# The key-table terms of a relative-position attention: from 32 window products to one skewed table product, through DRAM

## The chip, the cores and the metric

The kernel runs on one core of one Trainium2 chip. The metric is the device time of one execution in microseconds (us); lower is better. Engines are named as the profile names them: PE (TensorE matmul), PEld (its weight loads), DVE (VectorE), ACT (ScalarE), POOL (GpSimd) and SP (SyncE, which here only issues DMAs).

## The reference

Eight sequences of 256 tokens pass through an embedding, one attention block and one feed-forward block, at model width 192, with 12 heads of 64. What the change touches is the key side of the relative-position term:

```python
q, k, v = (qkv[0], qkv[1], qkv[2])                      # [8, 12, 256, 64] each
attn = einsum('bhqd,bhkd->bhqk', q, k) * scale
iv, ih = _rel_indices(n, 14)                            # [256, 256]; token 0 has index 0
r_p_k = tab_kv[iv] + tab_kh[ih]                         # tables of 30 rows of 64
attn = attn + einsum('bhqd,qkd->bhqk', q, r_p_k) * scale
attn = softmax(attn)
out = einsum('bhqk,bhkd->bhqd', attn, v)
r_p_v = tab_vv[iv] + tab_vh[ih]
out = out + einsum('bhqk,qkd->bhqd', attn, r_p_v)
```

Tokens 1 to 255 form a grid of 17 rows and 15 columns. `iv` depends only on the difference of two tokens' rows, `ih` only on the difference of their columns.

## The kernel before

**The score operand.** For each head, Q holds 96 partitions: 64 of the scaled query, 17 with the query's product with the vertical table at each of the 17 key rows, and 15 with the horizontal one at each of the 15 key columns. K holds the 64 key values and, below, a fixed 0/1 matrix `key_hot` that says in which row and column a key lies. One f32 product of depth 96 (L910) then gives query times key plus both table terms. The change is in how partitions 64 and up of Q are made. Q and K each have two buffers, for the even and the odd sequence ("batch" from here on).

**Steps.** `plan` spreads the work of one batch over 12 steps, one head a step. In step s all engines work on head s: PE its scores, DVE the maximum, ACT the exponentials; two steps later POOL's scaled probabilities are transposed on PE (`turn_p`), three steps later comes the product with V (`values`). POOL's `scale` of head h (L443) runs during step h+1. Beside this, each step gets tiles of side work, each in one of four PSUM banks: the front of the next batch (`x`, `k`, `q`, `a`, `b`, `v`), and the tail of the one before (`c0`, `r1`, `c1`, `o`). PE fills a tile (`fill`), ACT or DVE moves it out (`evacuate`). Tile `a` is the vertical table, 17 products of 90 columns in four tiles; tile `b` the horizontal one, 15 products of 102 columns in three. They stand in steps 4 to 7:

```python
    front(4, ("a", 0), ("a", 1))
    front(5, ("a", 2), ("a", 3))
    front(6, ("b", 0), ("b", 1))
    front(7, ("b", 2))
    front(8, ("v", 0), ("v", 1))
```

Each of these 32 products takes the queries of one grid row (or column) and a window of the table (`key_window`, of `key_rel_sb`). `c` and `r` tiles are the value tables of the tail (PE L944, DVE L567), `o` the output projection (PE L1010, DVE L539).

**Getting into Q.** Two heads share a product: pairs of heads lie at partitions 0 to 63 and 64 to 127 of `q_pair` and `k_pair`, and the results of `a` and `b` are staged in `k_pair`, whose keys have left by then. SP copies them into Q: `place_front` issues two DMAs of k, two of q, two of `a` and two of `b` for each batch (L378, L382). The first scores of a batch wait for all of them (`front_dma`, `k_sent`; L906, L907). SP issues one DMA after the other and waits for their data in between.

**Queues.** Each engine runs its instructions in the order written, so a wait holds all that stands behind it on that engine. POOL has `scale` and one `add_bias` for each batch; batches 1 to 6 are a loop, two batches a turn. At the start POOL also splits weights, and `val_sb` (L429).

Of the kernel before, what the change touches and what calls it, by code (L numbers as in the profile page):

```python
# [136 lines left out]
def build(nc, tok, etab, pe, qkw, proj_w, proj_b, key_rel, key_t0, val_rel, val_t0, key_hot, val_hot,  # L137
          ident_in, w1_in, b1_in, w2_in, out):
    with ExitStack() as ctx:
# [3 lines left out]
        def sem(name):  # L143
            return ctx.enter_context(nc.semaphore(name))
# [37 lines left out]
        a_stage, b_stage = k_pair[0:64], k_pair[64:128]  # L182
        Q = [sb(f"Q{p}", [AUG, H, S]) for p in range(2)]
# [30 lines left out]

        gT = [t[:, :, :] for t in (q_pair, k_pair)]
# [10 lines left out]
        zeroed = sem("zeroed")  # L226
# [27 lines left out]
        front_dma = sem("front_dma")  # L254
# [86 lines left out]
        def _(sp):  # L341
# [13 lines left out]
            sp.dma_start(K[0][DH:AUG, :, :], key_hot.unsqueeze(1).to_broadcast([REL, H, S])).then_inc(ld_hot, 16)  # L355
# [809 lines left out]
```

## Time and profile before

| | |
|---|---|
| median of 3 runs | 585.9 us (584.95 to 588.47) |
| the profiled execution | 586.24 us |
| its span, first to last instruction | 584.4 us |
| PE, ACT, DVE, POOL busy | 92%, 66%, 62%, 23% of the span |
| start until the first scores | 50.84 us |
| one batch of the middle | 58 us |

A line of the profile's page names engine, line of the kernel, operation and tiles; busy is the time in which the engine had something to do. An f32 product stands in the trace as two matmul instructions. Times in the stretches below are from the span's start. The batch of the middle that is read in detail begins its step 2 at 229.65 us. Step 4 begins at 239.20, step 5 at 245.00 (244.99), step 6 at 250.25, step 7 at 256.27, step 8 at 260.55 and step 9 at 266.29.

### The profile page before, as it was taken

How to read it: one execution, taken by the hardware profiler on the slowest of the kernel's cores; microseconds unless marked ns; L12 is line 12 of the kernel's file. 1: busy time of each engine (PE TensorE's matmuls, PEld its weight loads, DVE VectorE, ACT ScalarE, POOL GpSimd, SP SyncE). 2: the span in 40 equal slices, each digit the busy share in tenths (PEclk: the TensorE clock that was granted, in tenths of full speed). 3: DMA queues.
4: the chain of work that ended last, by engine and by line, in shares of the span. 5: the costliest groups of instructions: out<-in, count | busy, mean ns of one | idle time of the engine just before them, and what ended most of it. 6: DMA issues, size and time to landing. Idle time of an engine off the chain costs nothing.

```text
span 584.4 us, 11075 instructions
## 1 busy us (share of the span) xinstructions
PE 539.4 (92%) x3776; PEld 512.7 (88%) x3776; DVE 362.9 (62%) x872; ACT 383.9 (66%) x1020; POOL 133.0 (23%) x129
## 2 busy tenths in 40 slices
PE   4986998999989998999899989998999888889997
PEld 4985998899989997999899889998998777779996
DVE  5503347866776677667766876687668997742220
ACT  3453777777687767776877677768776876634331
POOL 5530222221232113211322132213222354000000
PEclk9956998999999999999999999999999998869999
DMA  9862411050105010500050005000501100000001
GB/s 232 218 113 48 82 39 17 2 109 14 15 2 109 16 15 4 109 15 13 1 109 20 11 4 109 16 13 1 109 22 33 70 2 1 1 1 28 17 24 41
DMA packets 27859, 26.34 MB, mean 45 GB/s; under 512 B 6269, under 2 KB 26564, under 8 KB 27588
## 3 DMA queue, kind: packets, MB, share of 16 engines
q1 hardware_dynamic: 27658, 25.53, 19.5%
q8 instruction: 34, 0.56, 0.4%
q14 instruction: 23, 0.19, 0.1%
q10 hardware_dynamic: 144, 0.07, 0.1%
HBM read 8.29 MB, written 2.36 MB: 18 GB/s over the span
## 4 chain that ended last, share of the span: by engine, by line
issue 48%; PE 21%; POOL 13%; DVE 7%; SPq 4%; DMA 3%; ACT 2%; POOLq 1%; ACTq 0%; DVEq 0%
POOL P L443 12%; PE bank L897 6%; PE bank L1067 5%; DVE OT L567 3%; DMA K<-k_pair 2%; PE bank L1010 2%; PE bank L992 2%; SPq L352 1%; PE bank L910 1%; DVE negmax L748 1%; PE bank L920 1%; POOL h_sb L437 1%; PE bank L983 1%; SPq L347 1%; DMA K<-in_key_hot 1%
## 5 line engine op out<-in xcount | busy, mean ns | idle before, releaser
L443 POOL TENSOR_TENSOR P<-P,rden 128x512 f32<-128x512 f32 x96 | 99.8, 1040 | 344.7 <-DVE rden L753 344.7
L567 DVE TENSOR_TENSOR OT<-bank,OT 64x225 f32<-64x225 f32 (+2 forms) x224 | 102.2, 456 | 51.3 <-PE bank L944 47.1
L910 PE MATMUL bank<-K,Q 96*128 96x256 f32 x384 | 104.1, 394 | 7.7 <-DMA K<-in_key_hot 4.1
L609 ACT ACTIVATE PT_hi<-bank 128x512 fp32r<-128x512 f32 x96 | 57.3, 597 | 68.6 <-PE bank L920 68.5
L600 ACT ACTIVATE P<-bank,negmax 128x256 f32<-128x256 f32 x192 | 88.4, 465 | 15.1 <-DVE negmax L748 13.9
L748 DVE TENSOR_REDUCE negmax<-bank 128x2 f32<-128x512 f32 x96 | 66.2, 690 | 28.8 <-PE bank L910 26.2
L910 PEld LDWEIGHTS bank<-K,Q 96*128 96x128 f32 x384 | 68.8, 196 | 13.5 <-issue 8.1
L617 ACT ACTIVATE WT<-bank 32x256 fp32r<-32x256 f32 x192 | 72.1, 376 | 11.0 <-PE bank L935 1.3
L920 PE MATMUL bank<-ident,P 128*128 128x128 f32 x384 | 59.7, 278 | 10.6 <-POOL P L443 10.6
L920 PEld LDWEIGHTS bank<-ident,P 128*128 128x128 f32 x384 | 47.1, 142 | 25.2 <-POOL P L443 17.2
L134 DVE TENSOR_TENSOR PT_lo<-bank,PT_hi 128x512 fp32r<-128x512 f32 x96 | 64.9, 676 | 5.4 <-ACT PT_hi L609 5.1
L494 ACT ACTIVATE k_pair<-bank 128x512 f32<-128x512 f32 (+4 forms) x96 | 55.6, 598 | 15.8 <-PE bank L992 6.2
L933 PE MATMUL bank<-PT_hi,V_hi 128*96 128x256 f32 x192 | 62.2, 324 | 0.2 <-issue 0.2
L897 PE MATMUL bank<-x_hi,wa_hi 128*128 128x256 f32 x192 | 54.9, 295 | 7.8 <-DVE x_lo L134 7.8
L944 PE MATMUL bank<-WT,val_sb 96*64 96x90 f32 (+1 forms) x528 | 57.2, 258 | 1.2 <-DVE OT L567 1.0
L934 PE MATMUL bank<-PT_hi,V_lo 128*64 128x256 f32 x192 | 54.5, 284 | 0.0
L935 PE MATMUL bank<-PT_lo,V_hi 128*96 128x256 f32 x192 | 54.4, 283 | 0.0
L897 PE MATMUL bank<-x_hi,wa_lo 128*128 128x256 f32 x192 | 52.4, 284 | 0.0
L944 PEld LDWEIGHTS bank<-WT,val_sb 96*64 96x64 f32 x528 | 49.3, 148 | 2.0 <-DVE OT L567 1.7
L992 PE MATMUL bank<-q_pair,key_rel_sb 128*128 128x102 f32 x240 | 46.2, 360 | 2.3 <-ACT k_pair L494 2.3
L983 PE MATMUL bank<-q_pair,key_rel_sb 128*128 128x90 f32 x272 | 46.1, 338 | 0.8 <-ACT q_pair L494 0.8
L897 PEld LDWEIGHTS bank<-x_hi,wa_hi 128*128 128x128 f32 x192 | 37.1, 193 | 9.9 <-issue 9.9
(92 smaller groups left out, 976.7 us busy)
## 6 DMA issues: line engine op xcount, KB each, us to landing
K<-k_pair SPq DMA_DIRECT2D x16, 384.0 KB, 5.5
Q<-q_pair SPq DMA_DIRECT2D x16, 384.0 KB
Q<-k_pair SPq DMA_DIRECT2D x16, 102.0 KB
out<-OT SPq DMA_DIRECT2D x8, 192.0 KB, 1.9
Q<-k_pair SPq DMA_DIRECT2D x16, 90.0 KB
K<-in_val_rel SPq DMA_DIRECT2D x3, 264.0 KB, 6.7
K<-in_qkw SPq DMA_DIRECT2D x2, 384.0 KB, 6.6
K<-in_qkw SPq DMA_DIRECT2D x4, 192.0 KB, 6.5
```

The lines of the kernel that those rows point to most:

```text
L134: return eng.tensor_tensor(low, whole, high.bitcast(F32), ALU.subtract)
L443: pool.tensor_tensor(P[h % 3][:], P[h % 3][:], rden[:, h % 4, :].unsqueeze(2).to_broadcast([128, TC, S]), ALU.mult).then_inc(probs_scaled, 1)
L567: ins = eng.tensor_tensor(dst, src, dst, ALU.add)
L600: ins = act.activation(P[h % 3][:, t, :], score_bank[h % 2][:, t * S:t * S + S], ACT.Exp, bias=negmax[:, h % 4, t:t + 1], accum_out=den[:, ...
L617: ins = act.activation(WT[h // HALF][r0:r0 + REL, h % HALF, :], u_bank[DH:AUG, 0:S], ACT.Copy)
L748: dve.tensor_reduce(negmax[:, h % 4, :], score_bank[h % 2][:, :].rearrange("p (t s) -> p t s", t=TC), AX.X, ALU.max, negate=True).then_inc ...
L897: ins = mm(out_t, *((x, wt) if x_stays else (wt, x)), start=(n == 0), stop=(n == len(terms) - 1))
L910: ins = mm(score_bank[h % 2][:, t * S:t * S + S], Q[b.par][:, h, t * 128:t * 128 + 128], K[b.par][0:AUG, h, :], start=True, stop=True)
L920: ins = pe_.transpose(pt_bank[:, k * S + t * 128:k * S + t * 128 + 128], P[h % 3][:, t, k * 128:k * 128 + 128], ident[:])
L933: mm(U[0:AUG], V_hi[p][:, k, h, :], PT_hi[h % 2][:, k, :], start=(k == 0), stop=False)
L944: return mm(out_t, val_sb[:, g * DH:g * DH + DH], by_query(WT[f])[:, queries, :], start=True, stop=True)
L992: ins = mm(G[:, m * CN:m * CN + CN], key_window(ROWS + g), by_query(q_pair)[:, 1 + g:S:SIDE, :], start=True, stop=True)
```

## The change

The products of a query with all offsets of both tables are now taken at once. `tab_k` holds, for each head of a pair, 29 columns of horizontal and 33 of vertical offsets (62 of 64), block-diagonal, so one product of 256 columns gives all of them for two heads: six products for each batch (tile `a`, now three tiles of two). What a query needs of them is a window that slides with its row (or column). That skew is made by addresses: ACT writes the results with one grid row's queries together (`rows_first`, in `k_pair`), SP writes that to DRAM (`row_dram`), and reads it back with a step that grows by one table row for each grid row. Vertical: twelve DMAs, one for each head, go from DRAM straight into partitions 64 to 81 of Q, in runs of 15 values (60 bytes). Horizontal: POOL first reorders to `cols_first` (in `q_pair`), SP writes this to DRAM too, two DMAs read it back skewed into staging rows 96 to 111, and POOL copies them into Q (`place`), one copy for the even heads and one for the odd. Token 0 has a small tile `z` that DVE moves.

Of each batch's DMAs the four k and q ones remain; four of `a` and `b` become two writes and fourteen reads. The `v` tiles of step 8 are now in steps 6 and 7. The operand is 112 deep. POOL's loop is written out. At the start POOL clears partitions 64 to 95 of both Q buffers. `key_rel` and its two loads, and a memset, are gone.

```diff
-    front(5, ("a", 2), ("a", 3))
+    front(5, ("a", 2), ("z", 0))
     tail(5, ("r1", 3), ("c1", 0))
-    front(6, ("b", 0), ("b", 1))
     tail(6, ("c1", 1))
+    front(6, ("v", 0))
     tail(7, ("c1", 2))
-    front(7, ("b", 2))
+    front(7, ("v", 1))
     tail(8, ("o", 0))
-    front(8, ("v", 0), ("v", 1))
...
-            sp.wait_ge(zeroed, 1)
-            for e in range(2):
-                r = slice(64 * e, 64 * e + 64)
-                sp.dma_start(key_rel_sb[r, 0:NGRP + 2, 32 * e:32 * e + 32], key_rel).then_inc(ld_rel, 16)
-                sp.dma_start(key_t0_sb[r, :], key_t0).then_inc(ld_rel, 16)
+            sp.dma_start(tab_k_sb[:], tab_k).then_inc(ld_rel, 16)
+            sp.dma_start(tab_0_sb[:], tab_0).then_inc(ld_rel, 16)
+            sp.dma_start(key_t0_sb[:], key_t0).then_inc(ld_rel, 16)
...
+            def skewed(dram, first_row, rows, pair=None):
+
+                row, groups = PAIRS * (S - 1), SIDE if pair is None else ROWS
+                n = row // groups
+                if pair is None:
+                    return bass.AP(dram, first_row * row, [[row, rows], [row + n, groups], [1, n]])
+                return bass.AP(dram, first_row * row + SIDE * pair, [[row, rows], [row + n, groups], [1, SIDE]])
...
+                sp.wait_ge(moved["a"], b.at(TILES["a"], TILES["a"]))
+                sp.dma_start(row_dram.ap(), by_row).then_inc(row_sent, 16)
+                sp.wait_ge(col_ready, b.at(1, 1))
+                sp.dma_start(col_dram.ap()[0:3 * DH // 2], by_col[0:3 * DH // 2]).then_inc(col_sent, 16)
+                sp.wait_ge(row_sent, b.at(16, 16))
+                if b.k == 0:
+                    sp.wait_ge(q_zeroed, 1)
+                for h in range(H):
+                    sp.dma_start(Q[b.par][DH:DH + ROWS + 1, h, 1:S].rearrange("p (a c) -> p a c", c=SIDE),
+                                 skewed(row_dram, DH * (h % 2) + 2 * SIDE - 1, ROWS + 1, h // 2)).then_inc(av_in, 16)
+                sp.wait_ge(col_sent, b.at(16, 16))
+                for e in range(2):
+                    sp.dma_start(rel_stage[e][KROWS - SIDE - 1:KROWS].rearrange("p (c f) -> p c f", c=SIDE),
+                                 skewed(col_dram, DH * e, SIDE + 1)).then_inc(ah_in[e], 16)
...
+                if h == 0:
+                    pool.wait_ge(rel_placed, PLACES * (b.k + 1))
+                elif b.exists(1) and PLACE_AT < h <= PLACE_AT + PLACES:
+                    pool.wait_ge(rel_placed, PLACES * (b.k + 1) + h - PLACE_AT)
...
+            def columns_first(b):
+
+                pool.wait_ge(moved["a"], b.at(TILES["a"], TILES["a"]))
+                pool.wait_ge(filled["z"], b.at(1, 1))
+                pool.wait_ge(q_sent, b.at(32, 32))
+                pool.tensor_copy(cols_first.rearrange("p c r a -> p a r c"), rows_first).then_inc(col_ready, 1)
+
+            def place(b, n):
...
+                pool.wait_ge(ah_in[n], b.at(16, 16))
+                r = slice(KROWS - SIDE - 1, KROWS)
+                ins = pool.tensor_copy(dst[r].rearrange("p r (a c) -> p c r a", c=SIDE),
+                                       rel_stage[n][r].rearrange("p (c r a) -> p c r a", r=PAIRS, a=ROWS))
+                ins.then_inc(rel_placed, 1)
...
+                    if h == 5 and b.exists(1):
+                        columns_first(b.after(1))
+                    if PLACE_AT <= h < PLACE_AT + PLACES and b.exists(1):
+                        place(b.after(1), h - PLACE_AT)
...
+            for p in range(2):
+                ins = pool.memset(Q[p][DH:3 * DH // 2, :, :], 0.0)
+            ins.then_inc(q_zeroed, 1)
+            pool.wait_ge(q_zeroed, 1)
+            columns_first(Batch(0))
+            for n in range(PLACES):
+                place(Batch(0), n)
...
-                ins = copy(b_stage[:, :, 1:S].rearrange("p r (a c) -> p r c a", c=SIDE)[:, :, g[0]:g[0] + CPT, :],
-                           G[0:64, 0:CPT * CN].rearrange("p (c a r) -> p r c a", c=CPT, r=PAIRS))
+                ins = copy(rows_first[:, :, 2 * j:2 * j + 2, :].rearrange("p a r c -> p r a c"),
+                           G[:, :].rearrange("p (r s) -> p r s", r=2)[:, :, 1:S].rearrange("p r (a c) -> p r a c", c=SIDE))
...
-                    pe_.wait_ge(front_dma, b.at(16 * FRONT_DMAS, 16 * FRONT_DMAS))
+                    pe_.wait_ge(q_sent, b.at(32, 32))
+                    pe_.wait_ge(moved["z"], b.at(1, 1))
+                    pe_.wait_ge(rel_placed, b.at(PLACES, PLACES))
+                    pe_.wait_ge(av_in, b.at(16 * H, 16 * H))
...
-                    for m, g in enumerate(R_TILES[j]):
-                        ins = mm(G[:, m * RN:m * RN + RN], key_window(g),
-                                 by_query(q_pair)[:, 1 + SIDE * g:1 + SIDE * g + SIDE, :], start=True, stop=True)
+                    for r in range(2):
+                        ins = mm(G[:, r * S:r * S + S], tab_k_sb[:], q_pair[:, 2 * j + r, :], start=True, stop=True)
```

In the orders below, before's lines are those of the profile and the changed kernel's are its own.

On PE, in a batch of the middle, step 6 from its last product with V, up to the scores of step 7; before (`key_rel_sb` is the table, L944 the tail's `c1` tile, L910 the scores):

```order
L935 MATMUL bank<-PT_lo,V_hi 96x256
L129 REGISTER_ALU
L992 MATMUL bank<-q_pair,key_rel_sb 128x102 x5
L129 REGISTER_ALU
L992 MATMUL bank<-q_pair,key_rel_sb 128x102 x5
L944 MATMUL bank<-WT,val_sb 64x102 x5
L129 REGISTER_ALU
L910 MATMUL bank<-K,Q 128x256 x2
```

The same place now (L1007 is the `c1` tile, L957 the first `v` tile, L973 the scores):

```order
L998 MATMUL bank<-PT_lo,V_hi 96x256
L1007 MATMUL bank<-WT,val_sb 64x102 x5
L957 MATMUL bank<-wa_hi,x_hi 128x384
L957 MATMUL bank<-wa_hi,x_lo 128x384
L957 MATMUL bank<-wa_lo,x_hi 128x384
L957 MATMUL bank<-wb_hi,x_hi 128x384
L957 MATMUL bank<-wb_lo,x_hi 128x384
L129 REGISTER_ALU
L973 MATMUL bank<-K,Q 128x256 x2
```

Ten products of the table are gone there, and a `v` tile, which came two steps later, stands behind the `c1` tile.

On POOL, one batch now, from `add_bias` on (L476 is `scale`, L484 `columns_first`, L496 `place`); before, the same stretch was `add_bias` and then nothing but ten `scale`:

```order
L466 TENSOR_TENSOR h_sb<-h_sb,pb_sb 128x384 [waits hn_ready]
L476 TENSOR_TENSOR P<-P,rden 128x512 [waits rden_ready] x4
L484 COPY q_pair<-k_pair 128x17x6x15 [waits q_sent,filled_z,moved_a]
L476 TENSOR_TENSOR P<-P,rden 128x512 [waits rden_ready] x3
L496 COPY Q<-k_pair 16x15x6x17 [waits ah_in0,probs_scaled]
L476 TENSOR_TENSOR P<-P,rden 128x512 [waits rel_placed,rden_ready]
L496 COPY Q<-q_pair 16x15x6x17 [waits ah_in1,probs_scaled]
L476 TENSOR_TENSOR P<-P,rden 128x512 [waits rel_placed,rden_ready]
```

The copy to `cols_first` stands between the scales of heads 5 and 6, the two copies into Q behind those of heads 8 and 9, and each waits for a DMA with the next `scale` behind it.

On SP, one batch, before (17 partitions are `a`, 15 are `b`):

```order
L378 DMA K<-k_pair 64x6x256 x2
L378 DMA Q<-q_pair 64x6x256 x2
L382 DMA Q<-k_pair 17x6x256 x2
L382 DMA Q<-k_pair 15x6x256 x2
L378 DMA K<-k_pair 64x6x256 x2
```

Now:

```order
L398 DMA Q<-q_pair 64x6x256 [waits moved_q]
L398 DMA Q<-q_pair 64x6x256
L400 DMA rel_by_row<-k_pair 128x1530 [waits moved_a]
L402 DMA rel_by_col<-q_pair 96x1530 [waits col_ready]
L407 DMA Q<-rel_by_row 18x17x15 [waits row_sent]
L407 DMA Q<-rel_by_row 18x17x15 x11
L411 DMA k_pair<-rel_by_col 16x15x102 [waits col_sent]
L411 DMA q_pair<-rel_by_col 16x15x102
L395 DMA K<-k_pair 64x6x256 [waits k_ready,scores_ready]
```

Both horizontal reads stand behind all twelve vertical ones, and these behind the write that waits for POOL.

## Rows read from the trace of the kernel before

**Rows 1.** The page: busy time of the engines.

```profile
PE 539.4 (92%) x3776; PEld 512.7 (88%) x3776; DVE 362.9 (62%) x872; ACT 383.9 (66%) x1020; POOL 133.0 (23%) x129
```

**Rows 2.** Steps 4, 6, 8: us, PE, PEld, DVE, ACT, POOL busy; clock, DMA.

```profile
239.20:245.00 5.80, 5.80 (x48) 5.65 (x46) 2.84 (x7) 4.13 (x12) 1.04 (x1) 1.00 0.83 173
...
250.25:256.27 6.02, 6.02 (x42) 5.85 (x40) 3.40 (x9) 4.13 (x11) 1.04 (x1) 1.00 0.05 17
...
260.55:266.29 5.74, 5.74 (x38) 5.58 (x38) 3.29 (x7) 3.92 (x11) 1.04 (x1) 1.00 0.25 36
```

**Rows 3.** The table's products alone (PE, PEld, POOL), `a` and then `b` tiles.

```profile
238.80:250.00 11.20, 5.98 (x38) 5.85 (x38) 0.00 (x0) 1.00 0.48 102
250.00:262.00 12.00, 5.64 (x30) 5.20 (x30) 0.00 (x0) 1.00 0.05 17
```

**Rows 4.** PE from step 8 to the next batch: start, us, instruction.

```profile
260.55 1.04 PE L910 MATMUL bank<-K,Q 96*128 96x256 f32 x4
261.43 0.60 PE L920 MATMUL bank<-ident,P 128*128 128x128 f32 x4
...
262.57 2.11 PE L1010 MATMUL bank<-pw_sb,OT 128*128 128x192 f32 x12
264.39 0.47 PE L897 MATMUL bank<-wa_hi,x_hi 128*128 128x384 f32 x1
...
266.29 1.03 PE L910 MATMUL bank<-K,Q 96*128 96x256 f32 x4
...
277.19 1.11 PE L910 MATMUL bank<-K,Q 96*128 96x256 f32 x4
```

**Rows 5.** Side work by shape, five batches: busy, mean ns, idle before.

```profile
L567 DVE TENSOR_TENSOR OT<-bank,OT 64x255 f32<-64x255 f32 x62 | 37.1, 599 | 15.3 <-PE bank L944 14.0
L134 DVE TENSOR_TENSOR V_lo<-bank,V_hi 128x384 fp32r<-128x384 f32 x20 | 10.7, 555 | 5.7 <-ACT V_hi L494 5.6
L533 DVE TENSOR_TENSOR bank<-bank,val_t0s 1x384 f32<-1x384 f32 x10 | 5.5, 549 | 2.0 <-PE bank L897 2.0
...
L494 ACT ACTIVATE k_pair<-bank 64x510 f32<-64x510 f32 x15 | 15.6, 1041 | 2.2 <-PE bank L992 2.1
...
L494 ACT ACTIVATE k_pair<-bank 64x450 f32<-64x450 f32 x15 | 8.0, 536 | 2.5 <-PE bank L983 2.5
```

**Rows 6.** POOL: one scale, and groups by shape.

```profile
252.92 1.04 POOL L443 TENSOR_TENSOR P<-P,rden 128x512 f32<-128x512 f32 x1 [4.38 <-DVE rden L753]
...
L412 POOL MEMSET key_rel_sb<- 128x2240 f32 x1 | 2.0, 1964 | 0.0
L423 POOL CAST V_hi<-P 128x384 fp32r<-128x384 f32 x4 | 1.9, 506 | 0.1
```

**Rows 7.** DMAs: issue time on SP (ns, least, median, most); KB, us to landing.

```profile
L382 SPq DMA_DIRECT2D Q<-k_pair x32: 725/908/1622, 37.8 to 436.8; - x32
...
L378 SPq DMA_DIRECT2D K<-k_pair x16: 629/647/698, 23.9 to 409.6; - x16
...
K<-k_pair SPq DMA_DIRECT2D x16, 384.0 KB, 5.5
...
out<-OT SPq DMA_DIRECT2D x8, 192.0 KB, 1.9
```

**Rows 8.** Packets from 14 to 15 us; and a window while `a` is copied.

```profile
DMA packets 1492, 0.20 MB, mean 205 GB/s; under 512 B 1487, under 2 KB 1487, under 8 KB 1492
...
252.00:262.00 10.00, 10.00 (x69) 9.67 (x68) 6.43 (x13) 8.30 (x19) 2.08 (x2) 1.00 0.06 20
```

**Rows 9.** The start, in order of time: start, us, instruction, idle before.

```profile
8.07 6.91 SPq L352 DMA_DIRECT2D key_t_sb<-in_key_t  x1
...
33.83 4.65 POOL L134 TENSOR_TENSOR val_sb<-K,val_sb 32x2112 fp32r<-32x2112 f32 x1 [10.21 <-ACT val_sb L642]
...
35.93 1.86 ACT L494 ACTIVATE k_pair<-bank 64x450 f32<-64x450 f32 x6 [0.73 <-DMA K<-k_pair]
...
50.84 2.05 PE L910 MATMUL bank<-K,Q 96*128 96x256 f32 x4 [4.10 <-DMA K<-in_key_hot]
```

More of the change, by code:

```diff
@@ L26 @@
 AUG = DH + REL
+KROWS = 3 * DH // 2 + SIDE + 1
 NGRP = ROWS + SIDE
@@ L253, in build @@
         v0_added = sem("v0_added")
-        front_dma = sem("front_dma")
+        q_sent = sem("q_sent")
+        row_sent = sem("row_sent")
+        col_ready = sem("col_ready")
+        col_sent = sem("col_sent")
+        av_in = sem("av_in")
+        q_zeroed = sem("q_zeroed")
+        ah_in = [sem(f"ah_in{e}") for e in range(2)]
+        rel_placed = sem("rel_placed")
         k_sent = sem("k_sent")
@@ new lines, in place_front @@
+            def place_front(b):
+                k, e0 = b.k, DH // 2
+                wait(sp, scores_ready, b.at(H, -H))
+                sp.wait_ge(k_ready, b.at(1, 1))
+                for e in range(2):
+                    sp.dma_start(K[b.par][0:DH, e::2, :], k_pair[64 * e:64 * e + 64, :, :]).then_inc(k_sent, 16)
+                sp.wait_ge(moved["q"], b.at(TILES["q"], TILES["q"]))
+                for e in range(2):
+                    sp.dma_start(Q[b.par][0:DH, e::2, :], q_pair[64 * e:64 * e + 64, :, :]).then_inc(q_sent, 16)
+                sp.wait_ge(moved["a"], b.at(TILES["a"], TILES["a"]))
[9 more added lines that the diff above has]
+                sp.wait_ge(col_sent, b.at(16, 16))
+                for e in range(2):
+                    sp.dma_start(rel_stage[e][KROWS - SIDE - 1:KROWS].rearrange("p (c f) -> p c f", c=SIDE),
+                                 skewed(col_dram, DH * e, SIDE + 1)).then_inc(ah_in[e], 16)
@@ L463, in _ @@
             add_bias(Batch(0))
-            batch(Batch(0))
-            with pool.Fori(0, (B - 2) // 2) as i:
-                batch(Batch(1, i))
-                batch(Batch(2, i))
+            pool.wait_ge(emb_full, B)
+            pool.wait_ge(bias_added, 1)
+            for p in range(2):
[5 more added lines that the diff above has]
+                place(Batch(0), n)
+            for k in range(B - 1):
+                batch(Batch(k))
             for h in range(H):
@@ L501, in evacuate @@
             if j == 0 and kind in ("q", "k"):
-                wait(eng, front_dma, b.at(16 * FRONT_DMAS))
+                wait(eng, rel_placed, b.at(PLACES))
             if j == 0 and kind == "a":
@@ L1122 @@
     pe = np.stack([np.sin(angle), np.cos(angle)], axis=-1).reshape(S, D).astype(np.float32)
-    key_rel = np.zeros((NGRP + 2, REL, DH), np.float32)
-    key_rel[:ROWS, :ROWS] = rel_windows(a["tab_kv"], ROWS)
-    key_rel[ROWS:NGRP, :SIDE] = rel_windows(a["tab_kh"], SIDE)
-    key_rel[NGRP, :ROWS] = a["tab_kv"][0]
-    key_rel[NGRP + 1, :SIDE] = a["tab_kh"][0]
+    offset = np.concatenate([SIDE - 1 - np.arange(2 * SIDE - 1), ROWS - 1 - np.arange(2 * ROWS - 1)])
+    table = np.where(np.arange(offset.size)[:, None] < 2 * SIDE - 1, a["tab_kh"][np.clip(offset, -MAX_REL, MAX_REL) + MAX_REL + 1],
+                     a["tab_kv"][np.clip(offset, -MAX_REL, MAX_REL) + MAX_REL + 1])
+    tab_k = np.zeros((2, DH, 2, DH), np.float32)
+    tab_0 = np.zeros((2, DH, 2, 2 * DH), np.float32)
+    for e in range(2):
+        tab_k[e, :, e, :offset.size] = table.T
+        tab_0[e, :, e, DH:DH + ROWS] = a["tab_kv"][0][:, None]
+        tab_0[e, :, e, KROWS - SIDE - 1:KROWS - 1] = a["tab_kh"][0][:, None]
     val_rel = np.zeros((NGRP + 1, REL, DH), np.float32)
```

94 lines of the change are left out of this document (42 added, 52 removed).

## The prediction

> **What bounds the kernel now.** I read the page first: PE has work 92% of the span, the next engine 66% [rows 1]. A share over the whole span doesn't say who binds where the change works, so I then cut out steps 4, 6 and 8 of one batch: PE is busy for the whole of each (5.80 of 5.80, 6.02 of 6.02, 5.74 of 5.74), at granted clock 1.00, its upper level (2.4 GHz), while DVE and ACT are busy 2.8 to 4.1 us [rows 2]. In these steps PE is the bound, and what leaves it is time won until another engine, or the way of the table terms into Q, is later. The start is another stage: PE waits there, and its first scores come at 50.84 us [rows 9].
>
> **1. PE: table products.** They keep PE busy 5.98 us in the `a` tiles and 5.64 in the `b` tiles of a batch [rows 3]. Four instructions of 256 columns (a head's two score products) take 0.88 us from start to start (260.55 to 261.43), though 1.04 are shown as busy [rows 4]; so busy time overlaps the follower by about 0.16, and more at the narrow shapes: I take 0.2 for each of the four blocks. Now there are six products of 256 columns, 6 x 0.44 = 2.6, and two of 6 columns, of which the same number stood in the 5.98: 0.4, an estimate from 5.98 / 38 instructions x 4 = 0.6, less overlap. Sum 3.0. Gain: 11.6 - 0.8 - 3.0 = **7.8 us a batch**, 2.5 of them in steps 4 and 5, 5.3 in 6 and 7. The `v` tiles only move. Seven of eight fronts run beside heads (batch 0's runs at the start, where PE waits anyway). If nothing else were late: 7 x 7.8 = 55 us.
>
> **2. DVE in steps 6 and 7.** PE's own work for a head is 2.02 us (260.55 to 262.57), a `v` tile (264.39 to 266.29)/2 = 0.95 [rows 4]; with a `c1` tile (0.45, an estimate from its 5 products of 102 columns) step 6 would be 3.4 us on PE. DVE has 3.40 busy in step 6 now, of which one `c` tile is 2 x 0.60 [rows 2, 5]: 2.2 for the head. In steps 6 and 7 it now also gets a `v` tile each, 0.55 + 0.56 [rows 5]: 2.2 + 1.2 + 1.1 = 4.5. That is 1.1 more than PE, twice, and PE can run ahead only as far as two score banks let it. Between 0 (the lead covers it) and 2.5 (with tile `z`) a batch; I take 2.0, since the other steps around are as tight. ACT loses work: seven moves of 0.54 and 1.04 us [rows 5] become three. No term.
>
> **3. The way into Q.** This is the new chain, and the next batch's first scores wait for its end. Before, step 6 began at 250.25 and those scores at 277.19: 26.94 us [rows 4] (step starts stand with the table of times). PE's and DVE's own work would now fit in 26.9 - 5.3 + 2.0 = **23.6**. From the start of step 6 the chain is:
> - POOL ends head 5's scale at 252.92 + 1.04, so 3.71 after the step's start [rows 6];
> - `columns_first`, d;
> - SP issues the column write, 0.65 (nearest: the k copies, 0.63 to 0.70 [rows 7]). The row write was issued earlier; 783 KB, where two k copies of 384 KB land 5.5 us after issue, puts it at about the same 7 us, so I don't add it;
> - twelve vertical reads, 12 i;
> - the horizontal read: issue 0.65 and landing L behind it. 192 KB land in 1.9 from issue [rows 7], so L = 1.3 to 2.3; 1.6;
> - `place`, d; head 9's scale, 1.04; `place`, d.
>
> Together 6.05 + 3d + 12i + L. The second `place` then holds head 10's scale behind it, and PE's transposes wait for that.
>
> d: POOL's copy of 384 values takes 506 ns, 1.32 a value [rows 6]; 1530 values make 2.0 us. But these copies write with a stride. On ACT, 510 values written at a stride of 15 take 1041 ns where 450 at stride 1 take 536 [rows 5]: 1.71 times as long a value, 3.45 us. Bounds 2.0 and 3.45; I take 2.7, the middle, since the factor is of another engine.
>
> The Trainium skill ("SBUF — State Buffer", Door 1: The DMA port swizzle) says that SBUF is accessed in 16-byte lines and each access that crosses to a new line pays. By this the ACT row is no peculiarity of ACT, d would be at the upper end, 3.45, the chain 2.2 us longer a batch and the sum 18 us worse, with the start: rival C.
>
> i: the k copies (64 partitions) take 0.63 to 0.70, those of 15 and 17 partitions 0.73 to 1.62, median 0.91 [rows 7]. The new ones have 18 partitions and 306 runs of 60 bytes. Bounds 0.63 and 0.91 (the tail beyond is a rival); I take 0.75. The data must keep up: 1492 small packets moved in 1 us over 16 queues, 10.7 ns each in a queue [rows 8]. 12 x 306 = 3672 packets are 2.5 us over 16 queues and 39 over one; over four, 9.8, still about the issue time. A 17-partition copy used a single queue (share 0.06, one sixteenth [rows 8]), so 18 are not sure to use many; I take "four or more", and the rest goes to the rival.
>
> The Trainium skill ("DMA: Bandwidth & Descriptors", Why a DMA increments its semaphore by 16 and not by 1) says that the number of queues is the largest number up to 16 that divides both sides' outermost size: 1 for 17, which the share of 0.06 agrees with, and 9 for 18. By that the packets take 4.4 us and the issue time binds, as I have it.
>
> Central: 6.05 + 8.1 + 9.0 + 1.6 = **24.75 us**, which is over 23.6, so the chain and not PE ends the batch. A batch gains 2.5 + 26.94 - 24.75 = 4.7 us; seven, **33 us**. Low: 6.05 + 6.0 + 7.6 + 1.3 = 20.9, hidden, DVE binds, 2.5 + 26.94 - 23.6 = 5.8 a batch, 41 us (55 if DVE's 2.0 vanish too). High: 6.05 + 10.35 + 10.9 + 2.3 = 29.6, a batch gains -0.2, nothing.
>
> **4. The start.** Batch 0 has no heads to hide its chain. For it: SP loses the two loads of `key_rel`, behind the first of which it stood 6.91 us, so later loads and the k copy land earlier; ACT's move of `a`, which that copy released at 35.93, comes between 26.9 (an estimate: when its products begin) and 35.9, I take 31. POOL's `val_sb` (33.83, 4.65 long [rows 9]) moves with it to 29 to 33.7; `add_bias` 1.0; two memsets of 3072 values at 1964/2240 ns [rows 6], 5.4: 40.1. Then d, 0.65, 12i, 0.65 + L and two d: 40.1 + 2.7 + 0.65 + 9.0 + 2.25 + 5.4 = 60.1, **9.3 us later** than 50.84. Bounds: 5.4 (d, i and L low) and 19 (all high, loads no earlier: +4.9).
>
> **Sum.** 586.2 - 33 + 9.3 = 562.5: **563 us**. The profiled execution (586.24) and the median (585.9) differ by 0.3, so this is for both.
>
> **Rivals.**
> *A, PE keeps the bound.* d and i are at their lower ends, the chain hides, and 5.8 to 7.8 us a batch are won: 586 - 41 + 5.4 = 550, or 586 - 55 + 5.4 = 537. For it: PE's full steps, and the cheap issue of k copies. Against: the three POOL copies and twelve issues stand one behind the other.
> *B, SP's queue binds, and it is slower.* Mechanism: the horizontal reads stand behind the twelve vertical ones, so a dearer issue (or few queues) goes wholly into the chain, and POOL waits in `place` with two scales behind it. At 12i + the rest, the gain is eaten when seven batches win no more than the start costs, 1.5 us each with the start at 11: a chain of 27.9, i = 1.01 at d = 2.7. Rows reach 1.62. At i = 1.18: 6.05 + 8.1 + 14.2 + 1.6 = 29.9, -0.5 a batch, start 14.5: 586 + 3.5 + 14.5 = 604. Against: the median of odd shapes is 0.91.
> *C, strided copies at the upper end*, with i = 0.75: chain 27.0, 2.4 a batch, 17 us, start 11.6: 581. No change that shows.
>
> **Chances.** Forecast (550 to 578) 0.45; A 0.20 (537 to 550); C and its neighbours 0.12 (within 1%, 580 to 592, about what a measurement of this kernel can tell from no change); B 0.23, with few queues (0.05) in it. Faster by over 1% is the forecast and A: 0.65; same 0.12; slower 0.23. The range leaves out half of A's lower end and the worst of B: 542 to 604.
>
> **What would show it.** Per step: table products on PE fall from 11.6 to 3 us a batch (1). DVE has no idle time in steps 6 and 7, PE some (2). POOL's copies of 1530 values last 2.0 to 3.5 us; SP issues the vertical reads every 0.65 to 0.9 us; in `place` POOL waits for `ah_in` by a microsecond or two and PE's first scores of a batch for POOL (3). First scores at 56 to 64 us (4). It is wrong if SP's issues take over 1 us each, if the packets and not the issues set the pace, or if PE falls to the lower clock level in waits between batches: in none of rows 2 is it below 1.00.

## The result and the profile after

The changed kernel takes 555.31 us (median of 4 runs, 554.04 to 556.72) against 586.18 before (4 runs, 584.95 to 588.47): the ratio is 0.9465, 95% interval 0.9432 to 0.9499. The profiled execution took 555.15 us, its span is 553.4. The forecast was 563.

The page, busy time of the engines; it answers to [rows 1]:

```profile
PE 478.3 (86%) x3360; PEld 444.4 (80%) x3360; DVE 365.1 (66%) x888; ACT 354.2 (64%) x972; POOL 206.4 (37%) x154
```

PE lost 61.1 us of work, 7.6 for each of eight batches, and the kernel 31.1 us of time. To see where the rest went, I cut the span at the first scores of each batch: 50.84, 103.83, 160.91, ... 451.18 before, and 60.40, 107.53, 161.24, ... 421.26 after. The start got 9.56 us longer; batch 0 (its scores to those of batch 1) 5.86 shorter, batch 1 3.37, the five batches from there 30.25, or 6.05 each, and what follows 451.18 or 421.26 about 1.1 (133.2 to 132.1). The five batches 2 to 6, before and after, columns as in [rows 2]:

```profile
160.91:451.18 290.27, 279.75 (x2054) 267.46 (x2052) 206.07 (x476) 213.15 (x585) 67.25 (x65) 1.00 0.17 36
```

```profile
161.24:421.26 260.02, 243.50 (x1790) 225.69 (x1791) 206.28 (x486) 194.70 (x556) 111.49 (x81) 1.00 0.30 66
```

A batch lost 7.25 us of PE work and 6.05 of time: PE's idle time rose from 10.52 to 16.52 us, 1.2 a batch. The next windows, of one batch after, show where it stands: steps 4 and 5, 6 and 7, 8 and 9, 10 and 11.

```profile
232.69:240.99 8.30, 8.30 (x65) 7.63 (x64) 6.52 (x17) 6.53 (x19) 2.08 (x2) 1.00 0.58 120
240.99:247.90 6.91, 6.91 (x51) 6.60 (x49) 6.05 (x15) 4.85 (x14) 4.07 (x2) 1.00 0.28 113
247.90:257.72 9.82, 8.79 (x58) 7.74 (x58) 7.69 (x17) 7.55 (x24) 3.16 (x4) 1.00 0.58 102
257.72:265.32 7.60, 6.80 (x55) 6.41 (x53) 7.20 (x18) 5.00 (x15) 6.88 (x4) 1.00 0.00 1
```

PE is full in steps 4 to 7 and idle for 1.03 us in steps 8 and 9 and 0.80 in step 11. PE's own rows with a wait in this batch (the answer to the last of [rows 4] is the third) name who it waited for, POOL's scaling and then POOL's last copy:

```profile
249.61 0.66 PE L983 MATMUL bank<-ident,P 128*128 128x128 f32 x4 [0.69 <-POOL P L476]
254.28 0.65 PE L983 MATMUL bank<-ident,P 128*128 128x128 f32 x4 [0.34 <-POOL P L476]
265.32 1.12 PE L973 MATMUL bank<-K,Q 112*128 112x256 f32 x4 [0.80 <-POOL Q L496]
```

The table's products of this batch alone, `a` and then `z` (PE, PEld); before they were 5.98 and 5.64 [rows 3]:

```profile
232.00:242.00 10.00, 2.92 (x12) 2.13 (x12) 1.00 0.55 119
...
232.00:242.00 10.00, 0.51 (x4) 0.60 (x4) 1.00 0.55 119
```

The new way into Q in the same batch: SP's issues, and then POOL (start, us, instruction, idle before). Step 6 began at 240.99.

```profile
241.93 0.34 SPq L400 DMA_DIRECT2D rel_by_row<-k_pair  x1
247.97 0.32 SPq L402 DMA_DIRECT2D rel_by_col<-q_pair  x1
248.33 6.21 SPq L407 DMA_DIRECT2D Q<-rel_by_row  x12
254.59 0.37 SPq L411 DMA_DIRECT2D k_pair<-rel_by_col  x1
```

```profile
243.83 1.04 POOL L476 TENSOR_TENSOR P<-P,rden 128x512 f32<-128x512 f32 x1 [3.22 <-DVE rden L813]
244.81 3.13 POOL L484 COPY q_pair<-k_pair 128x1530 f32<-128x1530 f32 x1
...
258.09 2.89 POOL L496 COPY Q<-k_pair 16x1530 f32<-16x1530 f32 x1 [1.77 <-DMA k_pair<-rel_by_col]
261.12 1.04 POOL L476 TENSOR_TENSOR P<-P,rden 128x512 f32<-128x512 f32 x1
262.23 2.87 POOL L496 COPY Q<-q_pair 16x1530 f32<-16x1530 f32 x1
```

From step 6 to the next batch's first scores it is 24.33 us, 26.94 before. The start, POOL and then PE's first scores, which answer to [rows 9]:

```profile
30.20 4.64 POOL L134 TENSOR_TENSOR val_sb<-K,val_sb 32x2112 fp32r<-32x2112 f32 x1 [6.08 <-ACT val_sb L702]
34.93 1.01 POOL L466 TENSOR_TENSOR h_sb<-h_sb,pb_sb 128x384 f32<-128x384 f32 x1
36.05 5.25 POOL L525 MEMSET Q<- 32x3072 f32 x2
41.36 2.93 POOL L484 COPY q_pair<-k_pair 128x1530 f32<-128x1530 f32 x1
54.51 2.76 POOL L496 COPY Q<-k_pair 16x1530 f32<-16x1530 f32 x1 [10.22 <-DMA k_pair<-rel_by_col]
57.39 2.76 POOL L496 COPY Q<-q_pair 16x1530 f32<-16x1530 f32 x1
...
60.40 2.04 PE L973 MATMUL bank<-K,Q 112*128 112x256 f32 x4 [16.73 <-POOL Q L496]
```

The prediction named one more sign against it: PE falling to the lower clock level in waits between batches. In batches 2 to 6 the granted clock stays at 1.00. Ahead of batch 1's scores, though, PE is busy for only 8.59 of 14.53 us (from 93.00 on), and the first two steps of batch 1 then run at a mean granted clock of 0.74:

```profile
107.53:118.67 11.14, 10.71 (x62) 9.81 (x63) 7.02 (x16) 6.70 (x21) 2.94 (x3) 0.74 0.00 1
```

Before, these two steps took 9.55 us at 1.00. In the first two of batch 0 it is the other way round, 8.11 us at 0.69 against 9.62 at 0.53 before, so that over both batches the two nearly cancel.

### The profile page after: what moved, and what is told of

Its sections match the earlier page's. It is cut to its first block, busy times and chain, and to the rows that moved or that the text cites. A ratio compares the mean times of both kernels' runs of the same rounds, so it can differ in the third digit from the quotient of the medians.

```text
span 553.4 us, 10299 instructions
## 1 busy us (share of the span) xinstructions
PE 478.3 (86%) x3360; PEld 444.4 (80%) x3360; DVE 365.1 (66%) x888; ACT 354.2 (64%) x972; POOL 206.4 (37%) x154
## 4 chain that ended last, share of the span: by engine, by line
PE 45%; POOL 14%; DVE 13%; issue 9%; SPq 7%; DMA 7%; ACT 4%; POOLq 0%; DVEq 0%; ACTq 0%
PE bank L957 16%; PE bank L973 6%; SPq L407 6%; POOL Q L496 6%; DVE OT L627 6%; PE bank L1120 6%; DMA k_pair<-rel_by_col 4%; POOL P L476 4%; PE bank L983 3%; POOL q_pair L484 3%; DVE negmax L808 3%; PE bank L1063 3%; PE bank L1007 3%; PE bank L1042 2%; PE bank L998 2%
## 5 line engine op out<-in xcount | busy, mean ns | idle before, releaser
L476 POOL TENSOR_TENSOR P<-P,rden 128x512 f32<-128x512 f32 x96 | 99.8, 1040 | 215.7 <-DVE rden L813 213.6
L973 PE MATMUL bank<-K,Q 112*128 112x256 f32 x384 | 105.0, 397 | 24.1 <-POOL Q L496 24.1
L973 PEld LDWEIGHTS bank<-K,Q 112*128 112x128 f32 x384 | 69.4, 196 | 30.7 <-issue 25.2
L957 PE MATMUL bank<-x_hi,wa_hi 128*128 128x256 f32 x192 | 54.5, 293 | 8.9 <-DVE x_lo L134 8.9
L1007 PE MATMUL bank<-WT,val_sb 96*64 96x90 f32 (+1 forms) x528 | 56.9, 257 | 1.3 <-DVE OT L627 1.2
L957 PE MATMUL bank<-x_hi,wa_lo 128*128 128x256 f32 x192 | 52.3, 284 | 0.0
L1007 PEld LDWEIGHTS bank<-WT,val_sb 96*64 96x64 f32 x528 | 49.0, 146 | 2.7 <-DVE OT L627 1.8
L134 DVE TENSOR_TENSOR WT<-bank,WT 32x256 fp32r<-32x256 f32 x96 | 40.4, 420 | 8.0 <-ACT WT L677 4.9
L957 PEld LDWEIGHTS bank<-x_hi,wa_hi 128*128 128x128 f32 x192 | 36.7, 191 | 11.0 <-issue 11.0
L957 PE MATMUL bank<-x_lo,wa_hi 128*128 128x256 f32 x144 | 40.9, 284 | 0.0
L1063 PE MATMUL bank<-pw_sb,OT 128*128 128x192 f32 x192 | 36.3, 342 | 3.3 <-DVE OT L627 3.3
```

What stands on the lines that cost most here:

```text
L134: return eng.tensor_tensor(low, whole, high.bitcast(F32), ALU.subtract)
L957: ins = mm(out_t, *((x, wt) if x_stays else (wt, x)), start=(n == 0), stop=(n == len(terms) - 1))
L973: ins = mm(score_bank[h % 2][:, t * S:t * S + S], Q[b.par][:, h, t * 128:t * 128 + 128], K[b.par][0:KROWS, h, :], start=True, stop=True)
L1007: return mm(out_t, val_sb[:, g * DH:g * DH + DH], by_query(WT[f])[:, queries, :], start=True, stop=True)
```

## The experiments

The forecast holds three things: PE's work is what the time was made of (step 1), DVE takes 2.0 us of the gain back (step 2), and the way into Q ends each batch (step 3). The rival for the last is A: the way is hidden and PE with DVE keeps the pace. All kernels are edits of the changed one; each ratio is to the kernel before, measured again beside it (585.48 to 586.24 us).

**PE's work, doubled.**

```diff
-                    for r in range(2):
+                    for r in (0, 1, 0, 1):
                         ins = mm(G[:, r * S:r * S + S], tab_k_sb[:], q_pair[:, 2 * j + r, :], start=True, stop=True)
```

> Every product of the a tiles is done twice, into the same place: six more products of 256 columns a batch in steps 4 and 5. If PE binds there, as the prediction's first step has it, each adds its 0.44 us: 2.6 a batch, 18 over seven batches: 573. If another engine has come to bind in steps 4 and 5 as well: 555 to 565.

573.87 us, ratio 0.9775 (0.9727 to 0.9822). Batches 2 to 6 took 272.36 us instead of 260.02: 2.47 a batch, against 2.6. Steps 4 and 5 take 10.95 us instead of 8.30: there PE's work is time, one for one.

**The way, left out of batches 1 to 7.** In `place_front`, `columns_first` and `place`:

```diff
+                if b.k > 0:
+                    return
                 sp.wait_ge(moved["a"], b.at(TILES["a"], TILES["a"]))
...
+                if b.k > 0:
+                    pool.tensor_copy(by_col[:, 0:1], by_row[:, 0:1]).then_inc(col_ready, 1)
+                    return
...
```

`place` is shortened in the same way, PE waits for the vertical reads in batch 0 alone, and POOL's memsets cover 48 partitions instead of 32, in the same 5.25 us.

> For batches 1 to 7 the way into Q is left out: no row or column write, no skewed reads, and POOL's three copies of 1530 values shrink to one value a partition (the table terms of these batches are missing from the result); the products, the moves and the z column stay. It bounds what the way costs. By the prediction's sum PE and DVE alone need 23.6 us from step 6 to the next batch's scores against 24.33 in the trace of after: 0.7 to 1.7 us a batch, so 543 to 550 us. If the way is hidden: 555. If POOL's and the DMAs' work disturbs the whole batch: below 540.

549.71 us, ratio 0.9378 (0.9351 to 0.9404). By the time alone it fell into the first case. The stretches say something else: batch 0 up to batch 1's scores, and batches 2 to 6:

```profile
61.40:104.79 43.39, 40.69 (x261) 36.81 (x261) 24.90 (x56) 32.27 (x93) 11.88 (x14) 0.90 0.18 37
156.20:416.07 259.87, 245.42 (x1794) 226.57 (x1792) 205.94 (x486) 195.30 (x555) 69.81 (x80) 0.99 0.15 31
```

Five steady batches take 259.87 us without any way and 260.02 with it. In the run without it one place is slow for another reason, the first two steps of batch 5:

```profile
311.09:323.63 12.54, 10.16 (x66) 8.95 (x64) 8.37 (x22) 9.06 (x27) 3.12 (x3) 0.86 0.01 2
```

At a granted clock of 0.86 they take 12.54 us, where batch 3's took 11.31 at 1.00. Without this dip the five batches would take some 258.6 us, an estimate from these two figures, and the way would cost 0.3 us a batch. That is about as much as two traces differ where nothing in the loop was edited: with the start alone changed (below), the same five took 258.81. So in steady batches the way costs next to nothing.

What the edit won is in batches 0 and 1: 6.0 us (94.80 instead of 100.84); the start came 1.0 us later, at 61.40. In batch 0 no output work of an earlier batch stands beside the heads: step 6 to the next scores takes 18.93 us without the way and 23.98 with it. Over the whole batch 3.74 us of these 5.05 are left, as its first two steps took 9.41 us at a granted clock of 0.54, for 8.11 at 0.69 with the way. Of the 2.30 us won in batch 1, 0.93 are its first two steps, 10.21 us at 1.00 for 11.14 at 0.74. In a steady batch step 6 to the next scores is 23.34 without and 24.33 with. Most of the microsecond that the way costs ahead of the scores there is given back in steps 0 and 1 (11.31 us without the way, 10.22 with it, from 207.39 and 212.91). The windows of steps 6 to 11 without the way:

```profile
236.55:243.46 6.91, 6.91 (x51) 6.60 (x49) 6.05 (x15) 4.90 (x14) 1.17 (x2) 1.00 0.00 0
243.46:253.25 9.79, 8.80 (x59) 7.75 (x58) 7.65 (x17) 7.53 (x24) 3.31 (x4) 1.00 0.00 0
253.25:259.89 6.64, 6.64 (x54) 6.33 (x53) 6.24 (x16) 4.14 (x12) 1.23 (x2) 1.00 0.00 1
```

Steps 8 and 9 keep PE's idle microsecond, so that one is not the way's; only step 11's goes. DVE is busy 6.24 of 6.64 us in steps 10 and 11, and PE's next waits are again for POOL's scaling and DVE's `x_lo`.

**The way, shortened.** The horizontal reads stand in the middle of the vertical ones.

```diff
                 for h in range(H):
+                    if h == H // 2:
+                        sp.wait_ge(col_sent, b.at(16, 16))
+                        for e in range(2):
+                            sp.dma_start(rel_stage[e][KROWS - SIDE - 1:KROWS].rearrange("p (c f) -> p c f", c=SIDE),
+                                         skewed(col_dram, DH * e, SIDE + 1)).then_inc(ah_in[e], 16)
                     sp.dma_start(Q[b.par][DH:DH + ROWS + 1, h, 1:S].rearrange("p (a c) -> p a c", c=SIDE),
...
-                sp.wait_ge(col_sent, b.at(16, 16))
-                for e in range(2):
-                    sp.dma_start(rel_stage[e][KROWS - SIDE - 1:KROWS].rearrange("p (c f) -> p c f", c=SIDE),
-                                 skewed(col_dram, DH * e, SIDE + 1)).then_inc(ah_in[e], 16)
```

> Six vertical reads, then both horizontal reads, then the other six. If the way into Q ends the batch, the first placing copy starts about 3 us sooner, PE's wait of 0.80 us ahead of a batch's first scores goes, some of the waits of its transposes for POOL too (0.69 and 0.34 us in one batch): 6 to 10 us over seven batches, and 3 us at the start: about 545 us (542 to 549). If PE and DVE hold the pace and the way is hidden, only the start gains: 552.

549.09 us, ratio 0.9379 (0.9352 to 0.9406), at the edge of the first case. The start gained 1.36 us and not 3: the reads were issued 2.2 us sooner but took longer to land, behind the vertical reads' packets (issued at 48.69, placing from 53.15). Batches 0 and 1 gained 3.47, batches 2 to 6 1.47 together (258.55 us, which the kernel with only its start changed all but reached), though PE's wait ahead of their scores fell to between 0.26 and 0.41 us. It agrees with the run before: what counts is batches 0 and 1.

**DVE in steps 6 and 7: the `v` tiles back in step 8.**

```diff
-    front(6, ("v", 0))
...
-    front(7, ("v", 1))
     tail(8, ("o", 0))
+    front(8, ("v", 0), ("v", 1))
```

> Both tiles v0 and v1 back in step 8, where they stood before the change; all else as changed. If the way into Q sets the end of the batch, DVE's time in steps 6 and 7 is covered and nothing moves: 555 us, 552 to 558. If DVE there is a cost of its own of 2.0 us a batch, as the prediction's second step has it, and nothing else is late: 541. If step 8 now gets as much too long as steps 6 and 7 got shorter: 555 as well, but with step 8 longer by 2 us or more and PE never waiting for POOL ahead of the first scores.

555.05 us, ratio 0.9499 (0.946 to 0.9537): no change. Steps 6 and 7 take 5.59 us instead of 6.91; steps 8 and 9: 11.39 instead of 9.82; to the next scores 24.36 instead of 24.33. The slack moves with the tiles. The case of 541 is ruled out; neither of the others fits alone, as step 8 is 2.1 us longer and PE still waits 0.60 us for POOL ahead of those scores.

**The `v` tiles of steps 6 and 7 done twice.**

```diff
+                    for _ in range(2 if j < 2 else 1):
-                    ins = project(G[:, 0:6 * DH], True, slice(t0, t0 + 128), w_qkv, slice(n0, n0 + 6 * DH))
+                        ins = project(G[:, 0:6 * DH], True, slice(t0, t0 + 128), w_qkv, slice(n0, n0 + 6 * DH))
```

> The tiles v0 and v1 of steps 6 and 7 are projected twice, 0.95 us more of PE in each of these steps. If DVE is 1.1 us behind PE there, as the prediction's second step has it, or the way into Q ends the batch, PE's slack takes it: 555 to 558. If PE binds there too: 1.9 us a batch, 13 over seven: 568.

555.55 us, ratio 0.9456 (0.9408 to 0.9504): nothing. But the time is not taken up where it was expected. Steps 6, 7, 8 and 9 of one batch, then 11:

```profile
242.49:246.84 4.35, 4.35 (x33) 4.20 (x30) 4.09 (x11) 3.54 (x11) 1.51 (x2) 1.00 0.45 180
246.84:251.17 4.33, 4.33 (x31) 4.17 (x31) 3.67 (x9) 3.04 (x11) 3.58 (x2) 1.00 0.26 66
251.17:255.12 3.95, 3.95 (x27) 3.79 (x27) 3.35 (x7) 2.30 (x8) 0.46 (x1) 1.00 0.63 110
255.12:259.38 4.26, 4.26 (x33) 4.08 (x32) 2.70 (x7) 3.52 (x12) 1.62 (x2) 1.00 0.50 66
...
263.86:266.82 2.96, 2.31 (x18) 2.06 (x18) 2.88 (x8) 2.09 (x5) 2.81 (x2) 1.00 0.01 3
```

Steps 6 and 7 grow from 3.47 and 3.44 to 4.35 and 4.33: there PE binds. Steps 8 and 9 shrink from 5.01 and 4.81 to 3.95 and 4.26, and PE is now full in them: 1.61 us, of which 1.03 had been PE's idle time. 24.33 us from step 6 to the next scores, as without the extra 1.77 us of work.

**The queues: vertical reads of 17 partitions.**

```diff
-                    sp.dma_start(Q[b.par][DH:DH + ROWS + 1, h, 1:S].rearrange("p (a c) -> p a c", c=SIDE),
-                                 skewed(row_dram, DH * (h % 2) + 2 * SIDE - 1, ROWS + 1, h // 2)).then_inc(av_in, 16)
+                    sp.dma_start(Q[b.par][DH:DH + ROWS, h, 1:S].rearrange("p (a c) -> p a c", c=SIDE),
+                                 skewed(row_dram, DH * (h % 2) + 2 * SIDE - 1, ROWS, h // 2)).then_inc(av_in, 16)
```

> Each vertical read takes 17 partitions instead of 18; the eighteenth meets only zeros in K, so nothing that counts is left out. If the number of queues hangs on the partition count, as the single queue of the old copies of 17 partitions suggests, 12 x 289 packets of 60 bytes at 10.7 ns in one queue take some 37 us a batch and all of it goes into the way: first scores at about 88 us, and each batch some 25 to 30 us longer: 740 to 800 us. If SP merely issues such reads more slowly, 0.9 instead of 0.52 us: first scores at 65 and 4 us a batch, 585 to 590. If the count doesn't matter: 555.

729.16 us (one run), somewhat under the first case. SP's issues and POOL's first placing copy of one batch:

```profile
185.69 25.80 SPq L407 DMA_DIRECT2D Q<-rel_by_row  x12
211.54 2.04 SPq L411 DMA_DIRECT2D k_pair<-rel_by_col  x1
```

```profile
216.34 2.77 POOL L496 COPY Q<-k_pair 16x1530 f32<-16x1530 f32 x1 [22.68 <-DMA k_pair<-rel_by_col]
```

Twelve issues take 25.8 us instead of 6.2, and the read behind them 2.04 instead of 0.37, as if SP stood behind a full queue; how full the queue is, no run shows. POOL waits 22.68 us instead of 1.77. First scores come at 81.83, a steady batch takes 74.1 us. The one row that meets only zeros is worth 174 us. While nothing but the vertical reads of batch 0 runs, the share of the 16 queues is 0.09; with 18 partitions (the second row) it is 0.51:

```profile
50.00:60.00 10.00, 0.00 (x0) 0.00 (x0) 0.00 (x0) 0.00 (x0) 0.00 (x0) 0.50 0.09 8
```

```profile
48.50:50.50 2.00, 0.00 (x0) 0.00 (x0) 0.00 (x0) 0.00 (x0) 0.00 (x0) 0.50 0.51 42
```

The rule of the Trainium skill ("DMA: Bandwidth & Descriptors", Why a DMA increments its semaphore by 16 and not by 1) gives one queue for 17 rows and nine for 18. The trace agrees roughly for 17 (0.09 of sixteen is 1.4 queues) and well for 18 (0.51 is 8.2).

**The issue time: half the runs a read.** Each vertical read takes `[:, 0:9, :]` of its 17 groups.

> Each vertical read takes 9 of the 17 groups of columns, 162 runs of 60 bytes instead of 306 (the other groups' vertical terms are missing). If SP's issue time goes by runs, as 0.52 us for 306, 0.63 for 384 and 0.34 for 128 runs would have it, it falls to 0.36 to 0.40 us, and the horizontal reads start 1.5 to 2 us sooner. If it is a price per DMA: 0.52 us again.

552.79 us (one run). Twelve issues take 5.64 us instead of 6.2, so 0.47 each for 162 runs and 0.52 for 306. It is mostly a price per DMA; the guess by runs was wrong.

**The copies of POOL without a stride.**

```diff
-                pool.tensor_copy(cols_first.rearrange("p c r a -> p a r c"), rows_first).then_inc(col_ready, 1)
+                pool.tensor_copy(by_col, by_row).then_inc(col_ready, 1)
...
-                ins = pool.tensor_copy(dst[r].rearrange("p r (a c) -> p c r a", c=SIDE),
-                                       rel_stage[n][r].rearrange("p (c r a) -> p c r a", r=PAIRS, a=ROWS))
+                ins = pool.tensor_copy(dst[r], rel_stage[n][r].rearrange("p (r s) -> p r s", r=PAIRS))
```

> POOL's three copies of 1530 values write and read without a stride (the key-table terms land in the wrong columns, so they are wrong in the result); all else as changed. If the stride is what lifts d from 2.0 to 2.9 us, the copies take 2.0 to 2.1 us, first scores come 2.7 us sooner, and the loop gains no more than the 4.9 us that the reordered reads gained: 548 to 552. If a value costs the same at any stride: 2.8 to 3.1 us again, and 555.

544.75 us, ratio 0.9296 (0.9234 to 0.9357). The groups of the changed kernel, and of this one:

```profile
L484 POOL COPY q_pair<-k_pair 128x1530 f32<-128x1530 f32 x8 | 24.8, 3097 | 0.1
L496 POOL COPY Q<-k_pair 16x1530 f32<-16x1530 f32 x8 | 22.9, 2864 | 25.9 <-DMA k_pair<-rel_by_col 25.9
```

```profile
L484 POOL COPY q_pair<-k_pair 128x1530 f32<-128x1530 f32 x8 | 11.7, 1463 | 0.1
...
L496 POOL COPY Q<-k_pair 16x1530 f32<-16x1530 f32 x8 | 11.7, 1458 | 14.5 <-DMA k_pair<-rel_by_col 14.4
```

A strided copy takes twice the time of a flat one, with 16 partitions as with 128. The start gains 3.74 us, batches 0 and 1 5.82, batches 2 to 6 nothing (260.08 us; here too the first two steps of batch 5 take 12.51 us, at a granted clock of 0.86). That is more than the reordered reads won, and the same place.

**The same copies with strided reads instead of strided writes.**

```diff
-                pool.tensor_copy(cols_first.rearrange("p c r a -> p a r c"), rows_first).then_inc(col_ready, 1)
+                pool.tensor_copy(cols_first, rows_first.rearrange("p a r c -> p c r a")).then_inc(col_ready, 1)
...
-                ins = pool.tensor_copy(dst[r].rearrange("p r (a c) -> p c r a", c=SIDE),
-                                       rel_stage[n][r].rearrange("p (c r a) -> p c r a", r=PAIRS, a=ROWS))
+                ins = pool.tensor_copy(dst[r].rearrange("p r (a c) -> p r a c", c=SIDE),
+                                       rel_stage[n][r].rearrange("p (c r a) -> p r a c", r=PAIRS, a=ROWS))
```

> The same three copies of POOL with the same result, but walked in the order of their target: the writes lie side by side and the reads stride. If only strided writes cost, d falls from 2.9 to the 1.46 us of the flat copies and the time to their 544.7 us. If a strided read costs as much: 2.8 to 3.1 us, and 555. In between: 549.

558.75 us, ratio 0.9499 (0.9445 to 0.9553), the copies 3231 and 3011 ns. A strided read costs as much as a strided write. The Trainium skill ("GPSIMD Engine Reference", 7. Performance pitfalls for Q7 kernels) prices a read with a step over 8 bytes at half as much again; 3011 against 1458 ns is twice, and the run decides for this copy. The Trainium skill ("SBUF — State Buffer", Door 1: The DMA port swizzle) says that each access that crosses to a new 16-byte line pays. A price on either side, as measured here, agrees with that.

**The start: memsets ahead of the split of `val_sb`.**

```diff
+            pool.wait_ge(emb_full, B)
+            for p in range(2):
+                ins = pool.memset(Q[p][DH:3 * DH // 2, :, :], 0.0)
+            ins.then_inc(q_zeroed, 1)
+            pool.wait_ge(q_zeroed, 1)
             pool.wait_ge(val_split, 1)
             high_low(pool, val_sb[2 * REL:3 * REL], val_raw[2 * REL:3 * REL],
...
-            for p in range(2):
-                ins = pool.memset(Q[p][DH:3 * DH // 2, :, :], 0.0)
-            ins.then_inc(q_zeroed, 1)
-            pool.wait_ge(q_zeroed, 1)
             columns_first(Batch(0))
```

> POOL's two memsets of Q stand ahead of its split of val_sb, where it was idle for 6.08 us, and no longer behind it. If the start is POOL's chain as the prediction's fourth step has it, all behind them comes 5.25 us sooner: first scores at 55.1 us instead of 60.4, 550 us. If ACT's moves of a or the DMAs hold the start as well: first scores at 57 to 60, 552 to 555.

550.63 us, ratio 0.9408 (0.9393 to 0.9424); first scores at 55.65. Of the 5.25 us 4.75 came through: POOL's chain was the start's bound.

**Both edits that helped together.**

> Both edits that helped, together: POOL's memsets ahead of its split of val_sb, and the horizontal reads issued in the middle of the vertical ones. They touch different parts of the way, so their gains of 4.7 and 6.2 us should add: 543 to 546 us. If the reordered reads gained mostly at the start, where the memsets gain too: 547 to 549.

542.61 us (540.31 to 544.83), ratio 0.925 (0.9187 to 0.9313): the fastest kernel of this study, 2.3% under the changed one. The two gains add, 12.7 us where their sum is 10.9. First scores at 54.19, batches 0 and 1 97.45 us. With the copies walked in target order as well:

> The memsets ahead of val_sb, the horizontal reads in the middle of the vertical ones (542.6 us with these two), and the copies in the order of their target. If strided reads are cheap: the start gains 3 x 1.4 us more and the loop 1 to 3: 535 to 538. If they cost as strided writes do: 542 to 543.

545.68 us, ratio 0.93 (0.9253 to 0.9347), no faster than the run ahead of it: strided reads win nothing here either.

## Why the prediction came out

**Step 1 held.** 7.8 us of PE work a batch were forecast; 7.6 left over all, 7.25 by the stretch of five batches. That such work is time in steps 4 and 5 the doubled products show (2.47 for 2.6). Steps 4 and 5 went from 11.05 to 8.30 us, 2.75 where 2.5 stood.

**Step 2 had the size and not the place.** 2.0 us of the gain were to go to DVE in steps 6 and 7, with 4.5 us of DVE in each. It has 6.05 in both together, and PE is full. The idle time stands later, in steps 8, 9 and 11, 1.83 us in the batch shown, and the doubled `v` tiles were taken up there. The sign it named, DVE without idle time in steps 6 and 7, did not come (6.05 of 6.91 us). The size can be read without the way: steps 8 and 9 take 9.79 us against 9.99 before, though 1.9 us of `v` tiles have left them, so 1.7 us are taken back there. I charged DVE's work to the step that issues it, but it comes behind PE's tile and falls into the next ones. In steps 8 and 9 PE waits for POOL's scaling, which waits for DVE's `rden`; whether DVE's load or the length of a head's chain makes it late was not tried.

**Step 3 failed, at the words "so the chain and not PE ends the batch".** Its sum was near (24.75 forecast, 24.33 measured; 23.6 without the way, 23.34 measured), but in steady batches the microsecond between them is hardly paid: leaving the way out altogether leaves 259.87 of 260.02 us, or some 258.6 without the dip of the clock. The step compared the two only up to the next scores and took that moment for the end of the batch; what arrives there sooner waits in the next two steps. In batch 0, which I counted like the others, the way does end the batch, by 5.05 us to the next scores and 3.74 over the batch.

That steady batches gained 6.05 us and not 4.7 is mostly another matter, and that it lies near rival A's 5.8 shows nothing. Over the five, a batch gained 2.74 us in steps 4 and 5, 3.26 from step 6 to the next scores and 0.05 in steps 0 to 3. The forecast took 26.94 us for the stretch from step 6 before. That is the value of three of the five; in the other two, which end where PE's loop of two batches begins a new turn, PE waits longer ahead of the next scores:

```profile
220.31 1.13 PE L910 MATMUL bank<-K,Q 96*128 96x256 f32 x4 [1.71 <-issue]
...
336.76 1.13 PE L910 MATMUL bank<-K,Q 96*128 96x256 f32 x4 [1.88 <-issue]
```

The mean is 27.71 us, and 24.45 after, where PE waits for POOL there instead. Of the 1.36 us by which the forecast of a batch fell short, this base is 0.77, the chain 0.30 and steps 4 and 5 0.24. What PE waits for in those two places the profile does not show.

Inside the sum errors cancelled, so that it came near is in part luck: an issue took 0.52 us and not 0.75 (below its lower bound of 0.63; 2.8 us a batch), the horizontal read 3.5 us from issue to its copy and not 2.25, in part because it queues behind the vertical packets (with half their runs it landed after 3.0), and the copies 2.87 to 3.13 and not 2.7. Rival C's cause, the stride, was real, at 2.0 to 2.1 times a flat copy; what it missed is that a flat copy is 1.46 us and not 2.0.

**Step 4: 60.40 forecast as 60.1, partly by luck.** The copy began 1.3 us later than forecast (41.36), twelve reads took 2.9 less, the landing 1.3 more, the three copies 0.4 more. That POOL's memsets stand in it is shown: moved, they gave 4.75 us.

Rival B's place was right and its price not reached: with 17 partitions the issue takes 2.15 us and the kernel 729. The 7.7 us between 563 and 555.3 are the loop (39.5 us won and not 33, 6.5) and the end of the kernel (1.1).

## What to carry to other kernels

A chain that ends later than the work beside it costs only what the steps behind can't give back, so compare it with the period of the batch, not with the next meeting point; and look separately at the first batch, which has less work to hide it. A read of many short runs can stand or fall with the number of partitions it is cut over (here 729 us with 17, 555 with 18): try a row more before giving it up. Where an engine is idle at the start, what depends on nothing goes there first.

## What the runs showed of the hardware

A stride on either side of a POOL copy of f32 doubled it, from 1.46 us to 2.86 (writes) and 3.01 (reads) for 1530 values on 16 partitions. A vertical read's issue hardly depends on its runs (0.47 us for 162, 0.52 for 306), but it took 2.15 with one row fewer, where the share of the queues was 0.09 and not 0.51. And a wait has a price behind it: with 17 partitions PE stood for 19.77 us, the granted clock was 0.50 (the lower level, 1.2 GHz) from 210 us on and until after the next scores, and 1.00 only in the last of these windows.

```profile
210.00:220.00 10.00, 0.00 (x0) 0.00 (x0) 0.00 (x0) 0.00 (x0) 3.52 (x2) 0.50 0.14 23
...
223.41:226.00 2.59, 2.59 (x9) 2.12 (x9) 2.20 (x8) 1.41 (x6) 0.96 (x1) 0.50 0.00 0
226.00:229.00 3.00, 3.00 (x18) 2.93 (x17) 1.39 (x4) 1.89 (x5) 1.04 (x1) 0.55 0.00 0
229.00:235.00 6.00, 5.37 (x41) 4.99 (x41) 4.03 (x9) 4.86 (x16) 1.04 (x1) 1.00 0.01 1
```
